# Graph attention, two layers: the weighted sum of a slot behind the turn of the weights

## What was changed

Within a slot, the call of the weighted sum (with the transposes of the inverse sums behind its last piece) moves from right behind the scores to the end of the slot, behind window 1, the turn of the weights and window 2. The programs of the other engines and all waits stay as they are.

```diff
                 for n in range(fr.slots):
                     if fr.cur:
                         scores(fr, n)
+                    shared_turns(fr, n, 1)
+                    item, off = before(n, 2)
+                    if fr.has(off) and (fr.cur or off == -1):
+                        turn_probs(fr, item, off)
+                    shared_turns(fr, n, 2)
                     for piece in range(PIECES):
                         item, off = before(n, SLOT_SUM + piece)
                         if item % CHUNK == 0 and fr.has(off) and (fr.cur or off == -1) and item < ITEMS:
                             weighted_sum(fr, item // CHUNK, off, piece)
                             if piece == PIECES - 1:
                                 turn_inverse(fr, item // CHUNK, off)
-                    shared_turns(fr, n, 1)
-                    item, off = before(n, 2)
-                    if fr.has(off) and (fr.cur or off == -1):
-                        turn_probs(fr, item, off)
-                    shared_turns(fr, n, 2)
```

## The program it belongs to

```python
q, k = x @ Wq.T, x @ Wk.T                 # (8, 1024, 12, 32)
v = x @ Wv.T + bv
a = einsum('bnhd,bmhd->bhnm', q, k) * 384**-0.5 + bias   # bias: adj (layer 1), 2 * adj (layer 0)
a = softmax(where(all(a == 0, -1), -inf, a), -1)         # nan -> 0
o = einsum('bhnm,bmhd->bnhd', a, v).reshape(8, 1024, 384)
x = layernorm(x + o @ Wo.T + bo)
```

## Baseline

| | |
|---|---|
| median of 3 executions | 4136.19 us (4135.65 to 4136.56) |
| span of the profiled execution | 4134.1 us |
| mean granted TensorE clock, share of full | 0.995 |
| busy: TensorE matmul / weight load | 98% / 65% |
| busy: VectorE, ScalarE, GpSimd | 79%, 72%, 21% |
| one transpose of the weights (L531), one sum matmul (L552), one scores matmul (L519) | 275, 385, 472 ns |
| one shift on VectorE (L687), one exponential on ScalarE (L631) | 1280, 1146 ns |
| moving half of an item's turned weights: ScalarE (L640), VectorE (L710) | 597, 687 ns |
| DMA, mean over the span | 95 GB/s |

### One profiled run, no edit

One profiled execution on the slowest core, in us unless ns is written; L12 is line 12 of the kernel. 1 busy time (PEld: TensorE's weight loads), 2 busy tenths in 40 slices (PEclk: granted clock), 3 DMA queues, 4 the chain that ended last, 5 costly groups with the idle time before them and its releaser, 6 DMA issues.

```text
span 4134.1 us, 91629 instructions
## 1 busy us (share of the span) xinstructions
PE 4064.5 (98%) x31104; PEld 2701.2 (65%) x31104; DVE 3279.0 (79%) x5636; ACT 2962.9 (72%) x5313; POOL 857.9 (21%) x1873
## 2 busy tenths in 40 slices
PE   6999999999999999999999999999999999999998
PEld 3666666666666666666666666666666666666665
DVE  3787878878788787887878888787887888878786
ACT  3776867767677676867768677686776867768675
POOL 1122122221122212222211222121222122211222
PEclk8999999999999999999999999999999999999999
DMA  4332333424234242333423333243332334323331
GB/s 127 85 111 74 105 93 105 120 68 110 81 103 120 69 113 81 102 112 83 119 68 102 105 91 111 74 113 95 94 109 72 107 95 108 110 74 99 94 78 37
DMA packets 268419, 394.55 MB, mean 95 GB/s; under 512 B 61200, under 2 KB 147344, under 8 KB 267920
## 3 DMA queue, kind: packets, MB, share of 16 engines
q1 hardware_dynamic: 259216, 362.07, 32.7%
q0 software_dynamic: 8704, 26.22, 1.8%
HBM read 161.56 MB, written 25.17 MB: 45 GB/s over the span
## 4 chain that ended last, share of the span: by engine, by line
PE 97%; ACT 1%; issue 1%; DVE 1%; SPq 0%; DMA 0%; POOL 0%; DVEq 0%; ACTq 0%; POOLq 0%
PE ps_turn L531 34%; PE ps_out L552 19%; PE ps_scores L519 17%; PE ps_shared L462 12%; PE ps_shared L494 6%; PE ps_shared L482 6%; PE ps_out L503 2%; PE ps_shared L472 1%; SPq L326 0%; ACT probs L631 0%; DMA x_in<-in_x 0%; DVE probs_turned L710 0%; ACT x_turned L614 0%; DMA w_even<-in_weights 0%; ACT probs_turned L640 0%
## 5 line engine op out<-in xcount | busy, mean ns | idle before, releaser
L687 DVE CUSTOM_DVE_ANT_0 probs<-ps_scores,adj_sb,factors 128x1024 f32<-128x1024 f32 x1536 | 1966.7, 1280 | 145.8 <-PE ps_scores L519 116.3
L631 ACT ACTIVATE probs<-probs,neg_max 128x1024 f32<-128x1024 f32 x1536 | 1760.0, 1146 | 116.8 <-DVE neg_max L687 113.4
L531 PEld LDWEIGHTS ps_turn<-ident,probs 128*128 128x128 f32 x12288 | 1385.6, 141 | 537.9 <-issue 378.1
L531 PE MATMUL ps_turn<-ident,probs 128*128 128x128 f32 x12288 | 1628.7, 275 | 9.1 <-ACT probs_turned L640 3.8
L640 ACT ACTIVATE probs_turned<-ps_turn 128x512 f32<-128x512 f32 x1536 | 917.7, 597 | 856.3 <-PE ps_turn L531 840.7
L710 DVE COPY probs_turned<-ps_turn 128x512 f32<-128x512 f32 x1536 | 1055.1, 687 | 463.4 <-PE ps_turn L531 448.5
L519 PE MATMUL ps_scores<-k_stack,q_stack 128*128 128x512 f32 x3072 | 1201.4, 472 | 18.9 <-issue 10.6
L552 PE MATMUL ps_out<-probs_turned,values 128*32 128x256 f32 x12288 | 821.6, 385 | 0.8 <-ACT probs_turned L640 0.8
L519 PEld LDWEIGHTS ps_scores<-k_stack,q_stack 128*128 128x128 f32 x3072 | 498.9, 191 | 166.7 <-issue 81.0
L552 PEld LDWEIGHTS ps_out<-probs_turned,values 128*32 128x32 f32 x12288 | 321.2, 109 | 412.2 <-issue 247.0
L333 POOL TENSOR_TENSOR part_lo<-part_lo,part_hi 128x512 f32<-128x512 f32 x188 | 241.8, 1286 | 1446.4 <-ACT part_hi L610 1274.5
(11 more groups left out here) (39 smaller groups left out, 1603.3 us busy)
## 6 DMA issues: line engine op xcount, KB each, us to landing
adj_sb<-in_adj SPq DMA_DIRECT2D x64, 1024.0 KB, 5.2
k_stack<-part_hi SPq DMA_DIRECT2D x768, 64.0 KB, 2.0
k_stack<-part_lo SPq DMA_DIRECT2D x768, 64.0 KB, 2.0
q_stack<-part_hi SPq DMA_DIRECT2D x760, 64.0 KB, 2.0
q_stack<-part_lo SPq DMA_DIRECT2D x760, 64.0 KB, 2.0
out<-res POOLq DMA_DIRECT2D x126, 192.0 KB, 2.5
x_in<-out SPq DMA_DIRECT2D x66, 192.0 KB, 3.4
x_in<-in_x SPq DMA_DIRECT2D x64, 192.0 KB, 3.3
```

What stands on the lines that cost most here:

```text
L531: last = nc.tensor.transpose(ps_turn[:, half, P * k:P * (k + 1)], probs[:, n % RING, HALF * half + P * k:HALF * half + P * (k + 1)], ident[:])
L631: nc.scalar.activation(probs[:, n % RING, :], probs[:, n % RING, :], ACT.Exp, bias=neg_max[:, c % 2, col:col + 1], scale=-1.0, accum_out=r ...
L687: nc.vector.tensor_tensor_reduce(out=probs[:, n % RING, :], in0=ps_scores[:, n % 2, :], in1=adj_sb[:, qt, :], scale=consts[:, fr.odd, 0:1] ...
```

## Forecast, written ahead of the run

It took TensorE to bound the kernel. Border loads of about 29 us, less 7 us for pieces behind projections and some 6 us for entry, made about +16 us; with +2 us estimated for movers, it predicted 4152 us, between 4118 and 4185.

## Measured

Change in run time: +2.0%.

The changed kernel takes 4217.73 us (4214.03 to 4218.5, 4 executions) against 4135.92 us (4131.06 to 4136.56, 4 executions) before: ratio 1.020, 95% interval 1.0185 to 1.0214. It is slower by 82 us, well clear of the spread of the executions. The profiled execution took 4218.5 us, its span is 4216.8 us, its clock 0.996 of full; the file is 21 lines shorter, so L510 is the turn (L531 before), L531 the sum (L552), L498 the scores (L519), L689 and L619 the moves of the turned halves by VectorE and ScalarE (L710, L640).

A forecast was written before the change was run, and what follows sets the result against it.

The forecast's parts named there:

- TensorE bounds the kernel: Where the change acts, the chain of waits lies on TensorE for 97% of the span; its slots follow without idle time.
- The border: Scores' weight load behind the sum instead of the turn's: 0.05 us more for 576 pieces, about 29 us, less savings: +16 us.
- the 0.15 us that a piece costs beyond its own matmuls: Piece of the sum: 1.15 us against 1.00 us of matmuls; the rest taken as one unhidden weight load of the turn, 0.14 us.
- The saving of some 6 us: At the sum's start: entering from the turn's short transposes instead of the scores may save some 6 us.
- The waits of the other engines stay hidden: Turn 1 us earlier in its slot stays unharmed; only a chunk's last piece frees movers' buffers later, estimated +2 us.
- The strongest way to the other side: Sum entered 0.09 us a piece cheaper from 128-column transposes than 512-column scores, about 4115 us; faster by over 0.2%: 0.26.
- its own +2 us: Movers' buffers freed about 1 us later by a chunk's last piece: a few tenths of a microsecond in a few slots.

## Afterwards

### Why the prediction was wrong

The main cause of the 82 us is that the turn of the weights, and the shared turn ahead of it, start about 1 us sooner behind the scores of their slot, while ScalarE and VectorE, whose work follows the scores, empty the turned halves no sooner. Where one of them is late, TensorE now stands still and does its 1.00 us of sum afterwards; before, the sum ran in that time. With only the four chunks of such slots behind the turn the kernel took 4196.47 us, 61 us over before; with only the other eight, 4156.13 us, 20 us over.

- **TensorE bounds the kernel and the change removes no matmul.** Right. Its share of the chain was 97% before; it is 87% after.
- **The border: behind the sum a weight load is exposed, that of the scores is 0.05 us longer than that of the turn; about +16 us in all.** The size came out nearly right, its make-up only in part. A slot of scores, sum and turn goes from 2.49 to 2.53 us, 0.04 us a piece. The three chunks in which the trace shows least else lose 2.1, 1.5 and 1.2 us over 16 frames, 1.6 on the mean, which gives about 19 us for twelve (an estimate that still holds their small waits; the chunk from slot 91 on, with -0.4 us, crosses the border of two frames and is left out). The working had laid the 0.15 us that a piece costs beyond its own matmuls to one exposed weight load behind it. These lines of the trace of before, the slot without a sum and then the one with it, divide it otherwise:

```profile
1855.65 1.03 PE L531 MATMUL ps_turn<-ident,probs 128*128 128x128 f32 x8
1856.53 2.10 PE L482 MATMUL ps_shared<-w_odd,x_turned 128*128 128x384 f32 x6
...
1860.95 2.10 PE L482 MATMUL ps_shared<-w_odd,x_turned 128*128 128x384 f32 x6
```

From the scores to the turn (L531) it is 0.76 us (from 1854.89), to the sum 0.85 us (1858.17 to 1859.02), so 0.09 us lie ahead of the sum; from the turn to the values piece (L482) it is 0.88 us without the sum and 0.93 us behind it (from 1860.02), so only some 0.05 us lie behind. That the longer load of the scores makes the 0.04 us was read from two durations and tried by no run; that it comes so near to the 0.05 us of the forecast is in part luck. The saving of some 6 us that I gave the entry from short transposes isn't there: in the changed kernel it is 0.96 us from the first transpose to the sum and 0.87 us to the values piece, so the entry costs 0.09 us more from the transposes too. The Trainium skill, "TensorEngine Tiling (Array Packing)", section "Key Properties", says that changing the tiling mode drains TensorE; the trace agrees in so far as entering the 128 x 32 matmuls of the sum costs 0.09 us from either neighbour; no run shows the draining itself.
- **The waits of the other engines stay hidden, since the turn comes 1 us earlier on weights made two slots before; only the last piece of a chunk matters, +2 us.** This is the step that failed. It asked whether the turn's input is ready, and whether the sum frees the movers' buffers, but not whether the turn's output buffer is empty. The wait that it did look for, of the movers for buffers that the last piece frees, shows nowhere: of the slots right behind a last piece none grows by more than 0.01 us. The other waits are worth about 62 us (81 less 19, an estimate). Three kinds were found. In slot 36 VectorE is late because it waited 1.7 us for GpSimd's bias of a residual: with that bias one slot earlier the slot fell from 3.56 to 2.53 us, all of its loss but the border. In slots 51 and 59 ScalarE is late, since its split, its move of the input's turn and its move of the turned half come one behind the other in the slots before, which have no sum and take only 1.66 to 2.20 us: with half of ScalarE's exponential left out, the turn started 0.42 us sooner behind the scores, as ScalarE's move did, and the slots went from 3.56 to 3.14 us. In slot 3, which grew from 2.49 to 3.34 us, the trace shows the first half of the turn wait 0.22 us for ScalarE, and the second half 0.51 us for VectorE's move, which comes late behind the statistics of the layer norm; no run took these away, so that one is read, not tried. Slots 43, 67 and 75, the first of their chunks like slots 3, 51 and 59, lose 0.13 to 0.23 us each.
- **The strongest way to the other side, a cheaper entry into the sum, 4115 us.** The entry is no cheaper (0.09 us from either side), and no chunk gained more than 0.4 us.

The forecast of 4152 us left out its own +2 us: 4136 with 16 and 2 is 4154. That changes nothing beside the 62 us.

The row that could have told of the waits was in the trace of before: in slot 36 the scores started at 1419.76 us, VectorE's move ended at 1421.74 us, 1.98 us behind them, and the turn that needed its buffer had started at 1421.40 us with its other half first. A turn moved forward by 1 us had no slack there. Nor was the loss fixed to those slots: with the first piece of each chunk put back ahead of the turn, the kernel still took 4188.76 us, as movers that were still late met the next early turn.

The sum placed ahead of the turn is thus worth more as a filler than by its border: it gives the movers 1 us where they are late. GpSimd's bias one slot earlier and two turns of the input one slot later took 6 us off the changed kernel (4212.04 us; 15 us gained by the first, 10 lost by the second in the trace) and nothing off the kernel before (4135.87 against 4135.75 us).

### What to carry to other kernels

When work is moved within the program of the engine that binds, check for everything that now comes sooner not only its inputs but the buffers that it writes: from the timeline before, take the distance from a common event to the end of the mover, and to the start that needs it, in every slot of the period and not in a typical one. Independent work with slack belongs ahead of the instruction that may have to wait: here the first of four pieces of a sum, put back ahead of the turn by itself, took 29 of the 82 us off. Lateness of an engine that shows in no wait may be hidden by such work.

### What the runs showed of the hardware

- A switch between 128 x 128 and 128 x 32 matmuls has a small price: 0.09 us on entry, from the scores (0.85 against 0.76 us) and from the turn (0.96 against 0.87), and some 0.05 us on the turn behind it (0.93 against 0.88). With the scores in place of the turn behind the sum a slot took 2.53 us instead of 2.49.
- TensorE's busy share hid about 62 us of waits (an estimate): it is 98% in both kernels, and the idle time ahead of the turn is only 30.0 us, as the modelled ends of its pipelined matmuls reach into the waits. The distances between the starts of the scores gave 81.4 of the 82 us.
- The loss of separate chunks adds up nearly exactly: 61 us for four and 20 us for eight make the 82 us of all twelve, within 1 us.
